# Sums of weight blocks made in place, in two alternating ring slots, in a fused recurrent and feed-forward layer

### Which function is being tuned?

```python
# x: (8, 8192, 1024) float32; H = P = 1024, I = 4096
xn = layernorm(x)
# recurrence with a complex diagonal Lambda
Bu = einsum('ph,blh->blp', (B_re + 1j*B_im) * gamma[:, None], xn)
xs = associative_scan(xs_t = Lambda * xs_(t-1) + Bu_t)
s  = einsum('hp,blp->blh', C_re + 1j*C_im, xs).real + D * xn
# feed-forward gate
h  = relu(xn @ W1 + b1)          # 1024 -> 4096
g  = silu(h @ W2 + b2)           # 4096 -> 1024
out = x + s * g
```

### What was edited?

The ring gives up two slots instead of one. A piece is loaded into slot 5 or slot 4 in turn, the four subtractions leave all four sums in that slot (the scratch tile `tq` is gone and the sums lie in another order), and one store takes all four where there were two. Each slot has its own semaphores. The load of piece p+1 is issued ahead of the store of piece p and waits for the store of piece p-1. The two slots return to the end of the list of free slots, so that the fifth and sixth block of step 3's products use them first, and only these loads wait for all the pieces of their slot; before, the first block did.

```diff
-SUM = {"t1": 0, "t2": 1, "t4": 2, "t3": 3}
+SUM = {"t1": 0, "t3": 1, "t2": 2, "t4": 3}
...
+WORK_SLOTS = (SLOTS - 1, SLOTS - 2)
...
     if _n == WORK_FROM:
-        _free.remove(SLOTS - 1)
+        for _s in WORK_SLOTS:
+            _free.remove(_s)
     if _n == WORK_TO:
-        _free.insert(0, SLOTS - 1)
+        _free += WORK_SLOTS
...
                 if name in SUM:
-                    eng.wait_ge(d_sums, 128 * (group + 1))
-                if n == WORK_TO:
-                    eng.wait_ge(d_sums, 32 * PIECES)
+                    for d in d_sums:
+                        eng.wait_ge(d, 32 * (group + 1))
+                else:
+                    eng.wait_ge(*kept(first_kept(OWNER[12 + 4 * group + BLOCK[name]])))
+                if n in WORK_BACK:
+                    eng.wait_ge(d_sums[WORK_BACK.index(n)], 8 * PIECES)
...
         def load_piece(p):
             g = p // 4
-            if p > 0:
-                eng.wait_ge(d_sums, 32 * p)
+            if p > 1:
+                eng.wait_ge(d_sums[p % 2], 16 * (p // 2))
             else:
-                eng.wait_ge(*consumed(WORK_AFTER))
+                eng.wait_ge(*consumed(WORK_AFTER[p]))
...
-            eng.dma_start(bass.AP(work, 0, [[4096, 128], [1024, 4], [1, 1024]]),
+            eng.dma_start(bass.AP(work[p % 2], 0, [[4096, 128], [1024, 4], [1, 1024]]),
...
         def store_piece(p):
             g = p // 4
             eng.wait_ge(v_piece, p + 1)
             eng.dma_start(bass.AP(wt_d.ap().tensor, 4 * g * 128 * 4096 + (p % 4) * 1024,
-                                  [[4096, 128], [128 * 4096, 3], [1, 1024]]),
-                          bass.AP(work, 1024, [[4096, 128], [1024, 3], [1, 1024]])
-                          ).then_inc(d_sums, 16)
-            eng.dma_start(bass.AP(wt_d.ap().tensor, (4 * g + 3) * 128 * 4096 + (p % 4) * 1024,
-                                  [[4096, 128], [1, 1024]]), tq[:, :]).then_inc(d_sums, 16)
+                                  [[4096, 128], [128 * 4096, 4], [1, 1024]]),
+                          bass.AP(work[p % 2], 0, [[4096, 128], [1024, 4], [1, 1024]])
+                          ).then_inc(d_sums[p % 2], 16)
...
+        load_piece(0)
         for p in range(PIECES):
-            load_piece(p)
+            if p + 1 < PIECES:
+                load_piece(p + 1)
             store_piece(p)
...
-            eng.wait_ge(d_piece, 16 * (p + 1))
-            t = mark(eng.tensor_tensor(tq[:, :], b22, b12, ALU.subtract))
-            eng.wait_ge(*t)
-            t = mark(eng.tensor_tensor(b12, b12, b11, ALU.subtract))
-            eng.wait_ge(*t)
-            t = mark(eng.tensor_tensor(b22, b22, b12, ALU.subtract))
+            b11, b12, b22, b21 = [work[p % 2][:, j * 1024:(j + 1) * 1024] for j in range(4)]
+            eng.wait_ge(d_piece[p % 2], 16 * (p // 2 + 1))
+            t = mark(eng.tensor_tensor(b11, b12, b11, ALU.subtract))
+            eng.wait_ge(*t)
+            t = mark(eng.tensor_tensor(b12, b22, b12, ALU.subtract))
+            eng.wait_ge(*t)
+            t = mark(eng.tensor_tensor(b22, b22, b11, ALU.subtract))
             eng.wait_ge(*t)
             mark(eng.tensor_tensor(b21, b21, b22, ALU.subtract), v_piece)
```

More of the change, by code:

```diff
@@ L55 @@
 WB[("C", 0)], WB[("C", 2)], WB[("C", 3)], WB[("C", 1)] = 20, 21, 22, 23
+OWNER = {at: c for c, at in WB.items()}
 BLOCK = {"b11": 0, "b12": 1, "b22": 2, "b21": 3}
-SUM = {"t1": 0, "t2": 1, "t4": 2, "t3": 3}
+SUM = {"t1": 0, "t3": 1, "t2": 2, "t4": 3}
 STEPS = [(k, kind, i) for k in range(NSTEP)
@@ L80 @@
     _last[_s] = _n
-WORK_AFTER = max(n for n in range(WORK_FROM) if SLOT[n] == SLOTS - 1)
+WORK_AFTER = [max(n for n in range(WORK_FROM) if SLOT[n] == s) for s in WORK_SLOTS]
+WORK_BACK = [min(n for n in range(WORK_TO, N_ALL) if SLOT[n] == s) for s in WORK_SLOTS]
 KEEP_STEP = {c: 1 - i % 2 for i, c in enumerate(ORDER)}
@@ L145, in build_program @@
     gg = sb("gg", [128, TB * 512], F32)
-    tq = sb("tq", [128, 1024], BF16)
     d_rep = sb("d_rep", [128, H], F32)
@@ L163, in build_program @@
     xTf = xT.bitcast(F32)
-    work = ring[SLOTS - 1]
+    work = [ring[s] for s in WORK_SLOTS]
     PS = es.enter_context(nc.psum_tensor("PS", [128, 4096], F32))
@@ L178, in build_program @@
     d_keep = [sem(f"d_keep{i}") for i in range(SLOTS)]
-    d_piece = sem("d_piece")
-    d_sums = sem("d_sums")
+    d_piece = [sem(f"d_piece{i}") for i in range(2)]
+    d_sums = [sem(f"d_sums{i}") for i in range(2)]
     d_out = [sem(f"d_out{i}") for i in range(2)]
@@ L364, in load_piece @@
             g = p // 4
-            if p > 0:
-                eng.wait_ge(d_sums, 32 * p)
-            else:
-                eng.wait_ge(*consumed(WORK_AFTER))
-                if is_kept(WORK_AFTER):
-                    eng.wait_ge(*kept(WORK_AFTER))
+            if p > 1:
+                eng.wait_ge(d_sums[p % 2], 16 * (p // 2))
+            else:
+                eng.wait_ge(*consumed(WORK_AFTER[p]))
+                if is_kept(WORK_AFTER[p]):
+                    eng.wait_ge(*kept(WORK_AFTER[p]))
             for c in (("W2", g), ("W2", 4 + g), ("W2", 6 + g), ("W2", 2 + g)) if g < 2 else \
@@ L373, in load_piece @@
                 eng.wait_ge(*kept(first_kept(c)))
-            eng.dma_start(bass.AP(work, 0, [[4096, 128], [1024, 4], [1, 1024]]),
+            eng.dma_start(bass.AP(work[p % 2], 0, [[4096, 128], [1024, 4], [1, 1024]]),
                           bass.AP(wb_d.ap().tensor, (12 + 4 * g) * 128 * 4096 + (p % 4) * 1024,
-                                  [[4096, 128], [128 * 4096, 4], [1, 1024]])).then_inc(d_piece, 16)
+                                  [[4096, 128], [128 * 4096, 4], [1, 1024]])).then_inc(d_piece[p % 2], 16)
         def store_piece(p):
@@ L1054, in piece @@
         def piece(p):
-            blk = [work[:, j * 1024:(j + 1) * 1024] for j in range(4)]
-            b11, b12, b22, b21 = blk
-            eng.wait_ge(d_piece, 16 * (p + 1))
-            t = mark(eng.tensor_tensor(tq[:, :], b22, b12, ALU.subtract))
+            b11, b12, b22, b21 = [work[p % 2][:, j * 1024:(j + 1) * 1024] for j in range(4)]
+            eng.wait_ge(d_piece[p % 2], 16 * (p // 2 + 1))
+            t = mark(eng.tensor_tensor(b11, b12, b11, ALU.subtract))
             eng.wait_ge(*t)
-            t = mark(eng.tensor_tensor(b12, b12, b11, ALU.subtract))
+            t = mark(eng.tensor_tensor(b12, b22, b12, ALU.subtract))
             eng.wait_ge(*t)
-            t = mark(eng.tensor_tensor(b22, b22, b12, ALU.subtract))
+            t = mark(eng.tensor_tensor(b22, b22, b11, ALU.subtract))
             eng.wait_ge(*t)
```

### Where does the old version spend its time?

The page is one execution under the profiler, slowest core; times in us unless marked ns, Lnnn a source line. Parts: engine busy times, 40 slices in busy tenths (PEclk is TensorE's granted clock), DMA queues, the critical chain, the costliest instruction groups (busy, mean ns, idle before and its releaser), DMA issues.

```text
span 2733.6 us, 36605 instructions; the slowest of 8 cores (2715.5 to 2733.6 us)
## 1 busy us (share of the span) xinstructions
PE 2570.4 (94%) x12176; PEld 1174.3 (43%) x12176; DVE 2116.1 (77%) x2914; ACT 933.7 (34%) x1304; POOL 45.9 (2%) x80
## 2 busy tenths in 40 slices
PE   7679899939779999999999999999999999999997
PEld 3334344414334444444444444444444444444443
DVE  7927926476778979697987969697896969789795
ACT  4212313113234342433334343433334343343422
POOL 0000000010000000000000000000000000000000
PEclk9899999969899999999999999999999999999999
DMA  9999988755677685868678585867768586876755
GB/s 184 207 189 217 254 217 270 241 176 190 219 270 245 230 276 203 284 208 293 231 245 278 201 283 195 302 221 261 263 216 276 202 292 216 279 245 231 262 185 201
DMA packets 108423, 646.24 MB, mean 236 GB/s; under 512 B 10064, under 2 KB 10064, under 8 KB 41040
## 3 DMA queue, kind: packets, MB, share of 16 engines
q1 hardware_dynamic: 96048, 579.93, 62.3%
q0 software_dynamic: 12192, 63.97, 12.1%
HBM read 610.30 MB, written 71.30 MB: 249 GB/s over the span
## 4 chain that ended last, share of the span: by engine, by line
PE 78%; DMA 15%; DVE 5%; issue 2%; POOL 0%; DVEq 0%; SPq 0%; ACT 0%; POOLq 0%; ACTq 0%
PE PS L486 26%; PE PS L537 23%; PE PS L471 13%; PE PS L604 11%; DMA ring<-w 4%; DMA wt<-tq 3%; DMA ring<-wb 3%; DMA wb<-ring 3%; PE PS L499 2%; PE PS L514 2%; PE PS L437 1%; DMA out<-xt 1%; DVE yy L1005 0%; DVE tq L1059 0%; DVE ring L1061 0%
## 5 line engine op out<-in xcount | busy, mean ns | idle before, releaser
L486 PE MATMUL PS<-xT,ring 128*128 128x512 bf16 x4096 | 897.9, 380 | 19.5 <-DMA ring<-w 16.2
L486 PEld LDWEIGHTS PS<-xT,ring 128*128 128x128 bf16 x4096 | 401.4, 98 | 505.7 <-issue 25.1
L537 PE MATMUL PS<-ring,h 128*128 128x512 bf16 x2496 | 544.8, 380 | 15.9 <-DMA ring<-wb 15.9
L730 ACT ACTIVATE h<-PS,par_s 128x512 bf16<-128x512 f32 x512 | 352.2, 689 | 513.9 <-PE PS L486 513.9
L471 PE MATMUL PS<-xT,ring 128*128 128x512 bf16 x2032 | 449.0, 379 | 0.0
L537 PEld LDWEIGHTS PS<-ring,h 128*128 128x128 bf16 x2496 | 244.7, 98 | 311.9 <-issue 18.8
L1005 DVE TENSOR_TENSOR_SCAN yy<-ab,carry,pq 128x512 f32<-128x512 f32 x256 | 314.0, 1267 | 0.0
L471 PEld LDWEIGHTS PS<-xT,ring 128*128 128x128 bf16 x2032 | 198.8, 98 | 239.7
L723 ACT ACTIVATE vx<-PS,ab 128x1024 bf16<-128x1024 f32 x128 | 142.8, 1116 | 369.6 <-PE PS L471 353.3
L499 PE MATMUL PS<-ring,h 128*128 128x512 bf16 x768 | 171.5, 386 | 20.7 <-DMA ring<-w 20.7
L996 DVE TENSOR_TENSOR pq<-vx,cS 128x1024 f32<-128x1024 bf16 x128 | 156.8, 1225 | 27.6 <-DVE xsi L1021 18.0
(11 more groups left out here) (112 smaller groups left out, 1972.7 us busy)
## 6 DMA issues: line engine op xcount, KB each, us to landing
ring<-wb SPq DMA_DIRECT2D x309, 1024.0 KB, 6.3
ring<-wt SPq DMA_DIRECT2D x156, 1024.0 KB, 6.3
ring<-w POOLq DMA_DIRECT2D x36, 1024.0 KB, 30.8
xt<-x SPq DMA_DIRECT2D x15, 2048.0 KB, 10.4
out<-xt SPq DMA_DIRECT2D x30, 1024.0 KB, 8.8
wb<-ring SPq DMA_DIRECT2D x24, 1024.0 KB, 15.0
ring<-wb POOLq DMA_DIRECT2D x12, 1024.0 KB, 7.6
wt<-ring POOLq DMA_DIRECT2D x12, 768.0 KB, 6.7
```

The costliest lines, as they stand in the source:

```text
L486: inst = eng.matmul(bk(4 + mi % 4), w[:, o:o + 128], xT[:, kc * N:(kc + 1) * N], start=(kc == 0), stop=(kc == CH - 1))
L537: inst = eng.matmul(bk(bank), left(8 * half + jl, q), w[:, jl * 512:(jl + 1) * 512], start=(start and half == 0 and jl == 0), stop=(half = ...
L730: eng.activation(h1[:, mi * N:(mi + 1) * N], bk(4 + mi % 4), AF.Relu, bias=b1[:, mi:mi + 1]).then_inc(a_h1, 1)
```

### What were the times without the change?

| What | Before |
|---|---|
| time, median of 3 runs | 2725.75 us (2724.6 to 2728.61) |
| profiled execution, span of its slowest core | 2733.6 us (cores 2715.5 to 2733.6) |
| TensorE matmul busy | 2570.4 us, 94% |
| VectorE busy | 2116.1 us, 77% |
| ScalarE busy | 933.7 us, 34% |
| DMA, mean of the span | 236 GB/s |
| chain that ended last | PE 78%, DMA 15%, DVE 5% |
| of it, DMA `wt<-tq` and `ring<-wb` | 3% and 3% |

### What happened to the run time?

The edit saved 2.3% of the run time.

The changed kernel takes 2662.6 us (median of 4 runs, 2655.9 to 2666.0) against 2725.6 us; the ratio is 0.9769, 95% interval 0.9751 to 0.9788. It is faster by 63 us, of the 74 that were forecast. Comparisons here leave disturbed runs out; the profiled execution after is the one of 2666.0 us, with a span of 2665.0 us on its slowest core.

The account below looks back on a forecast made before the run. TensorE was taken to set the time nearly everywhere, standing still only around the pieces. Gains of 46.4 + 15.9 + 9 + 3 = 74 us from 2726 gave 2652 us, range 2640 to 2674.

Parts of the forecast that it names:

- a load that runs under a state: Pieces in steps 2 and 3: with two slots the next load runs while VectorE does a state; 91.2 us of waits.
- nearly vanish: VectorE's waits for piece loads, 64.4 us in step 2 and 26.8 in step 3, should nearly vanish with two slots.
- ready 18 us before TensorE needs `gg`: Step 2: without the 64.4 us of waits VectorE is ready at 545.2 us, 18 us before TensorE needs it.
- the 46.4 us: Step 2, TensorE's wait for VectorE's `gg` before the C products: all 46.4 us go, even with some 18 us of waits left.
- The 15.9 and 13.7 us: Step 3, TensorE's waits for the first product block's load and VectorE's sum: all 15.9 us go, 9 of the 13.7.
- The 9 us from `xT`: Step 3, TensorE's 13.7 us wait for a VectorE sum: 9 us go, since step 3 has less slack.
- The slow matmuls: Matmuls after TensorE's stalls, the first eight taking 3.57 us against 1.89 later: some 3 us come back.
- The cost that was feared: Denser DMA traffic, four ring slots for 36 chunks: strongest counter-case, each 2.1 us late, eats 74 us, gives 2728; slower 0.03.

### Why was the prediction nearly right, and 11 us too hopeful?

**The main cause.** A piece's load now runs while VectorE does a state, instead of starting when the store before it has landed, and it is issued ahead of the next store, which itself waits for VectorE's subtractions. VectorE's waits for pieces fell from 91.2 to 25.8 us. TensorE's three stops behind them (for VectorE's `gg` before the C products of step 2, for the first V2 block and for VectorE's sum in `xT` in step 3) fell from 46.4 + 15.9 + 13.7 = 76.0 us to 5.9 + 0 + 9.2 = 15.1 us, 60.9 us less; the medians differ by 63.0 us. With load and store put back in series, and everything else of the change kept, the kernel was as slow as before (ratio 1.0026). That mechanism was forecast, and it is right.

**The second slot alone gives only a part.** The prediction spoke only of a load that runs under a state. With the store issued ahead of the load, both still in flight together, VectorE waited 74.1 us in place of 25.8 and the ratio was 0.9934: 18 of the 63 us. The order of issue does two things. It gives the load a lead: ahead of the store it need not wait for the subtractions that the store waits for. The four pieces whose loads have this lead in the change account for 34.4 of the 48.3 us of waits between the two kernels, 5.3 to 12.2 us each with the store ahead and none in the change. And it decides which transfer is ahead where both are in flight: behind the store a load took 14.1 us, ahead of it 9.5, while the store went from 8.9 to 13.2 (medians of all 12 pieces). The other 13.9 us of waits fall on pieces without a lead; that the order in flight saves them is not shown, as at four of these pieces the kernel with the store ahead waited no longer (13.6 us against 15.1). The Trainium skill, page "DMA: Bandwidth & Descriptors", section "Two DMAs through the same engine are not ordered", says that within one queue of one DMA engine descriptors start in order but are pipelined. These median landing times agree with that: who is ahead lands sooner, and both overlap.

**The waits did not nearly vanish: the first step that failed.** The prediction had VectorE ready 18 us before TensorE needs `gg` if no piece waited, so it took the 46.4 us as gone even with some 18 us of waits left in step 2. 20.7 us were left, and the slack was smaller: of those 18 us, 3.3 existed only because TensorE was itself held up by ScalarE's `h` in the profile before (a wait of 3.3 us, absent after). 20.7 - (18.0 - 3.3) = 6.0 us should then reach TensorE; 5.9 did. With the store issued ahead of the load, 45.2 us of waits in step 2 led to a stop of 30.8, a slack of 14.4 again. The waits stay because a load waits for the store two pieces before it, which has the same slot: from the fourth piece of step 2 on GpSimd held the loads 12 to 22 us for such a store, and they lost their lead. With a quarter of each load this stop was gone, all the arithmetic kept, at 2648.7 and 2652.4 us.

**The 15.9 and 13.7 us are one stop, not two.** The sum counted the wait for the first V2 block as a gain of its own, due to the blocks that no longer wait for pieces. Returning the slots to the front, so that the first blocks wait for the pieces again, cost nothing (ratio 0.9736 against 0.9769, intervals overlapping). With load and store in series again that wait was gone as well and TensorE simply stood 45.2 us for `xT`, where both stops together had been 29.6; VectorE's waits in step 3 were 44.4 us in that run, against 26.8 before. Both stops were one late VectorE: these stops come to VectorE's waits in step 3 plus 1 to 5 us in every run (29.6 against 26.8 before, 45.2 against 44.4 in series, 33.6 against 28.9 with the store ahead, 9.2 against 5.1 after). The forecast for both, 15.9 + 9 = 24.9 us, came near the 29.6 - 9.2 = 20.4 measured because those waits fell from 26.8 to 5.1 us, not because of the place of the return.

**The 9 us from `xT` were 4.5: the term that was mis-sized.** The stop is 9.2 us with 5.1 us of waits in step 3, and 4.3 us with a quarter of each load and 1.2 us of waits. The forecast left 4.7; it would have held without most of those waits.

**The slow matmuls.** 3 us were counted; about 2 came back. The first block products take 13.98 us in place of 15.78. But the first eight C products take 3.57 us after a stop of 5.91 as they did after one of 46.39, so shortening that stop gave next to nothing back there.

**The cost that was feared did not come.** Four ring slots instead of five cost TensorE 1.2 us of waits for weights over the two steps. The denser traffic (0.89 of the DMA engines, 293 GB/s, against 0.82 and 256 in the same 115 us) shows in the pieces' own transfers instead.

Sum of what was missed: 5.9 us for `gg`, 4.5 for `xT`, 1.2 for weights and about 1 for the slow matmuls make 12.6, less the 3.3 us for `h` that were gained without being forecast; the forecast was 10.6 us below the time. Between the two profiled executions 68.6 us went. The three stops, `h`, the slow matmuls and the weights make 60.9 + 3.3 + 1.9 - 1.2 = 64.9 of them; another 3.1 us are TensorE's shorter waits for weights before the pieces begin, which the change does not touch. Left open: whether the residual waits come from the load's own bytes or from all the traffic, since the quarter load shrinks both, and what the order in flight is worth without the lead.

### What carries over to other kernels?

When a helper task is threaded into the program of an in-order engine, look at what its load waits for: a second buffer lets the load run under the work between, and the load should be issued ahead of the store that waits for the helper's own arithmetic. With the buffer but the store issued first, 18 of 63 us came. Then compare the waits that stay with the slack of the engine behind, not with zero, and take that slack net of delays that go with the change. Two stops in sequence that come from the same late engine are one term: with one of them gone and the engine as late as before, the other was longer (45.2 us where the two had been 29.6).

The Trainium skill, page "DMA: Bandwidth & Descriptors", section "Rules for kernel authors", advises to issue a DMA early, compute, and wait late. This case agrees, from 91.2 to 25.8 us of waits, with the addition that early in the issuing engine's program counted as well (74.1 us with the store issued first).

### What was not expected of the hardware?

Two transfers of 1 MB in flight together on GpSimd's queue landed sooner or later by their order: the load took 9.5 us and the store 13.2 with the load ahead, 14.1 and 8.9 with the store ahead, 7.8 and 6.3 in series (medians of all 12 pieces; with the load ahead some loads left alone). And a stop of 5.91 us was enough for the first eight matmuls behind it to take 3.57 us, as long as after 46.39 us; 1.89 is what eight take a few groups later, and what the first eight took where that stop was gone (a quarter of each load).
